# Statistics of the first eight key groups: f32 sums on VectorE and squares on ScalarE in place of narrow matmuls

**Profile.** The page is one execution under the profiler, slowest core; times in us unless marked ns, Lnnn a source line. Parts: engine busy times, 40 slices in busy tenths (PEclk is TensorE's granted clock), DMA queues, the critical chain, the costliest instruction groups (busy, mean ns, idle before and its releaser), DMA issues.

```text
span 2936.3 us, 42283 instructions; the slowest of 8 cores (2925.6 to 2936.3 us)
## 1 busy us (share of the span) xinstructions
PE 2758.7 (94%) x13448; PEld 1195.2 (41%) x13716; DVE 1325.8 (45%) x2218; ACT 1296.9 (44%) x1330; POOL 126.0 (4%) x244
## 2 busy tenths in 40 slices
PE   3999999998898999999999999999999998999999
PEld 3444444443343433333343434334444454544444
DVE  6221111214877777776767676661221133312111
ACT  6101010103788988888888989990000021100000
POOL 0000000000000000000000001001001000011000
PEclk9999999999999999999999999999999999999999
DMA  9977777756130303030312101509877869478832
GB/s 264 143 115 111 108 113 117 112 85 106 25 58 1 58 1 58 1 58 1 58 19 40 30 1 26 91 1 177 176 160 140 162 175 217 134 144 183 175 97 72
DMA packets 77028, 280.07 MB, mean 95 GB/s; under 512 B 8720, under 2 KB 9104, under 8 KB 62864
## 3 DMA queue, kind: packets, MB, share of 16 engines
q0 software_dynamic: 33616, 176.24, 37.8%
q1 hardware_dynamic: 38592, 84.33, 10.1%
q10 hardware_dynamic: 4608, 16.78, 2.0%
HBM read 417.89 MB, written 33.55 MB: 154 GB/s over the span
## 4 chain that ended last, share of the span: by engine, by line
PE 68%; ACT 11%; DVE 8%; DMA 6%; issue 5%; ACTq 0%; DVEq 0%; SPq 0%; another core or an unknown queue 0%
PE big L585 25%; PE big L421 15%; ACT uring L681 10%; PE big L500 9%; PE bank L514 7%; DMA xres<-xown 4%; PE big L397 2%; PE bank L399 2%; PE bank L360 2%; DVE tsum L859 2%; DVE tsum L863 2%; PE bank L469 1%; PE bank L479 1%; DMA qr<-xown 1%; DVE kwork L785 1%
## 5 line engine op out<-in xcount | busy, mean ns | idle before, releaser
L681 ACT ACTIVATE uring<-big,shift 128x1024 bf16<-128x1024 f32 (+1 forms) x1056 | 1114.3, 1099 | 153.7 <-PE big L500 114.4
L500 PE MATMUL big<-qr,KV 128*128 128x512 bf16 x2037 | 623.3, 380 | 42.0 <-ACT uring L681 31.4
L585 PE MATMUL big<-xnT,qr 128*128 128x512 bf16 x2754 | 613.6, 380 | 6.7 <-DVE xsum L1010 3.3
L514 PE MATMUL bank<-uring,KV 128*128 128x512 bf16 x2030 | 611.3, 379 | 7.9 <-DVE qr L906 5.2
L421 PE MATMUL big<-xnT,wq 128*128 128x512 bf16 x1988 | 450.2, 381 | 14.6 <-DVE xnT L778 6.5
L585 PEld LDWEIGHTS big<-xnT,qr 128*128 128x128 bf16 x2816 | 275.0, 98 | 333.0 <-issue 6.6
L1010 DVE TENSOR_TENSOR xsum<-big,xres 128x512 f32<-128x512 f32 x128 | 88.5, 692 | 545.0 <-DMA xres<-xown 230.3
L859 DVE TENSOR_TENSOR tsum<-uring 128x1024 bf16<-128x1024 bf16 x341 | 234.9, 689 | 217.6 <-ACT uring L681 215.2
L500 PEld LDWEIGHTS big<-qr,KV 128*128 128x128 bf16 x2080 | 172.2, 97 | 387.3 <-issue 291.2
L514 PEld LDWEIGHTS bank<-uring,KV 128*128 128x128 bf16 x2080 | 202.1, 97 | 255.6 <-issue 12.6
L421 PEld LDWEIGHTS big<-xnT,wq 128*128 128x128 bf16 x2048 | 197.4, 98 | 256.8 <-issue 30.9
(11 more groups left out here) (122 smaller groups left out, 1644.8 us busy)
## 6 DMA issues: line engine op xcount, KB each, us to landing
wq<-wqh POOLq DMA_DIRECT2D x32, 1024.0 KB, 10.0
xnT<-xt POOLq DMA_DIRECT2D x32, 1024.0 KB, 9.5
xnT<-woh POOLq DMA_DIRECT2D x48, 512.0 KB, 24.4
xnT<-wbh POOLq DMA_DIRECT2D x40, 512.0 KB, 26.1
qr<-xown SPq DMA_DIRECT2D x8, 2048.0 KB, 21.7
qr<-xt POOLq DMA_DIRECT2D x16, 1024.0 KB, 11.7
xe<-xt POOLq DMA_DIRECT2D x16, 1024.0 KB, 11.7
xres<-xown SPq DMA_DIRECT2D x64, 256.0 KB, 10.3
```

The costliest lines, as they stand in the source:

```text
L500: ins = t.matmul(to, key_tile(j), qr[:, 4096 + e * 512:4096 + (e + 1) * 512], start=True, stop=not masks)
L514: ins = t.matmul(ppv[e % 2], value_tile(j), u_t(b, 1, i), start=(j == 0), stop=(j == e))
L585: ins = t.matmul(yps[n % NB], raw3[:, tt, c * 128:(c + 1) * 128], ws[s % 3][:, c * 512:(c + 1) * 512], start=(c == 0), stop=(c == 31 and s ...
L681: s.activation(u_t(b, len(tiles)), big[b % 2][:, 0:n], AF.Exp, bias=shift[:], scale=SCALE).then_inc(a_exp, 1)
```

**Timings so far.**

| | us |
|---|---|
| median of 3 runs | 2939.33 |
| lowest, highest of them | 2934.13, 3294.15 |
| profiled execution, its own time | 2937.9 |
| its span on the slowest core | 2936.3 |
| spans of the 8 cores | 2925.6 to 2936.3 |
| PE busy in that span | 2758.7 (94%) |
| DVE, ACT busy in it | 1325.8 (45%), 1296.9 (44%) |

**Reference program.**

```python
# x: 1 x 8192 x 4096, f32; 32 query heads share one key head and one value head, HEAD_DIM 128
def _layernorm(x, axis=-1, eps=1e-5):
    m = jnp.mean(x, axis=axis, keepdims=True)
    v = jnp.var(x, axis=axis, keepdims=True)
    return (x - m) / jnp.sqrt(v + eps)
# attention on xn = _layernorm(x), causal
q, k, v = x @ wq, x @ wk, x @ wv
probs = softmax(where(causal, q k^T / sqrt(128), -inf))
x = x + (probs @ v) @ wo
# then x = x + ffn(_layernorm(x)): base product, bias, top-2 of 8 low-rank experts
```

**Change tried.** For the first eight groups the narrow matmuls go. Chunk by chunk (128x512), VectorE adds x to an f32 accumulator and ScalarE squares it into an f32 buffer, whose content VectorE adds to a second accumulator. One f32 matmul with a matrix of 1/4096 on each accumulator gives mean and mean square. The accumulators and the square buffer lie in the space of the masks and of the former squares; the masks and the selection matrix are loaded later, and `mean_w` shares the place of `sel`. A buffer `xe` is loaded again once projections, squares and sums have read it. The later groups keep the narrow matmuls. Left out of the diff below are the declarations of semaphores, the waits for the later loads, and the shifted counts of the later groups.

```diff
         masks = left(held, "masks", [128, 1024], BF16)
+        accs = masks[:].bitcast(F32)
...
+        sqf, accx = kwork[:, 0:1024].bitcast(F32), kwork[:, 1024:2048].bitcast(F32)
...
         sel = right(pk, "selsb", [128, 256], F32)
+        mean_w = sel[:, 0:128]
...
                 def mean(g):
-                    t.wait_ge(a_st, g + 1)
+                    if g >= NEARLY:
+                        t.wait_ge(a_st, g - NEARLY + 1)
+                        if g == NEARLY:
+                            t.wait_ge(c_sel, 16)
+                        t.matmul(kvb, sel[:, 0:128], kA[:], start=True, stop=True).then_inc(p_mu, 1)
+                        return
+                    t.wait_ge(d_ax, 32 * (g + 1))
                     if g == 0:
                         t.wait_ge(a_S, 1)
-                    t.matmul(kvb, sel[:, 0:128], kA[:], start=True, stop=True).then_inc(p_mu, 1)
+                    else:
+                        t.wait_ge(a_vt, g)
+                    t.matmul(kvb, mean_w, kA[:], start=True, stop=True).then_inc(p_mu, 1)
 
                 def mean_square(g):
                     if g >= NEARLY:
                         t.wait_ge(a_mu, g + 1)
-                    t.matmul(stat_bank(g), sel[:, 128:256], kA[:], start=True, stop=True).then_inc(p_ex, 1)
+                        t.matmul(stat_bank(g), sel[:, 128:256], kA[:], start=True, stop=True).then_inc(p_ex, 1)
+                        return
+                    t.wait_ge(d_as, 32 * (g + 1))
+                    if g >= 1:
+                        t.wait_ge(d_var, g)
+                    t.matmul(stat_bank(g), mean_w, kC[:], start=True, stop=True).then_inc(p_ex, 1)
...
@@ -391,19 +410,17 @@
                     if q == 0 and g >= 2:
                         t.wait_ge(d_kr, g - 1)
                         t.wait_ge(d_vr, g - 1)
-                    for part in (2 * q, 2 * q + 1):
-                        for c in range(4 * part, 4 * part + 4):
-                            x = xe[j % 2][:, (c % 8) * 512:(c % 8 + 1) * 512]
-                            k = t.matmul(kps[g % 2], wkv_early(c, 0), x,
-                                         start=(c == 0), stop=(c == NCHUNK - 1))
-                            v = t.matmul(vps[g % 2], wkv_early(c, 1), x,
-                                         start=(c == 0), stop=(c == NCHUNK - 1))
-                        if part == 7:
-                            k.then_inc(p_k, 1)
-                            v.then_inc(p_v, 1)
-                        if part == 0 and g >= 1:
-                            t.wait_ge(d_var, g)
-                        stat_part(g, part, xe[j % 2])
+                    for c in range(8 * q, 8 * q + 8):
+                        x = xe[j % 2][:, (c % 8) * 512:(c % 8 + 1) * 512]
+                        k = t.matmul(kps[g % 2], wkv_early(c, 0), x,
+                                     start=(c == 0), stop=(c == NCHUNK - 1))
+                        v = t.matmul(vps[g % 2], wkv_early(c, 1), x,
+                                     start=(c == 0), stop=(c == NCHUNK - 1))
+                    if q == 3:
+                        k.then_inc(p_k, 1)
+                        v.then_inc(p_v, 1)
+                    else:
+                        v.then_inc(p_eq, 1)
...
+                def early_squares(j, r):
+                    if r == 0:
+                        s.wait_ge(c_xe[j % 2], 16 * (j // 2 + 1))
+                    if 8 * j + r >= 1:
+                        s.wait_ge(d_as, 8 * j + r)
+                    s.activation(sqf, xe[j % 2][:, r * 512:(r + 1) * 512], AF.Square,
+                                 bias=0.0, scale=1.0).then_inc(a_sqf, 1)
+
                 def copy_stats(g):
-                    s.wait_ge(p_st, g + 1)
-                    if g >= 1:
-                        s.wait_ge(d_v, g)
+                    s.wait_ge(p_st, g - NEARLY + 1)
+                    s.wait_ge(d_v, g)
                     s.copy(kA[:], stat_bank(g)).then_inc(a_st, 1)
...
                 for hid in range(2, 64):
+                    now = EARLY_QUARTER.get(hid)
+                    if now is not None:
+                        for r in range(4):
+                            early_squares(now, r)
                     copy_query(hid)
...
                     if j is not None and j % 4 == 3:
                         copy_values(j // 4)
-                    j = EARLY_QUARTER.get(hid)
-                    if j is not None and j % 4 == 3:
-                        copy_stats(j // 4)
+                    if now is not None:
+                        for r in range(4, 8):
+                            early_squares(now, r)
...
+                def early_sums(j, r):
+                    g, q, k = j // 4, j % 4, 8 * j + r
+                    x = xe[j % 2][:, r * 512:(r + 1) * 512]
+                    first, last = q == 0 and r == 0, q == 3 and r == 7
+                    if r == 0:
+                        v.wait_ge(c_xe[j % 2], 16 * (j // 2 + 1))
+                    if k >= 1:
+                        v.wait_ge(d_ax, k)
+                    if last and g >= 1:
+                        v.wait_ge(d_v, g)
+                    if first:
+                        v.tensor_copy(accx, x).then_inc(d_ax, 1)
+                    else:
+                        v.tensor_tensor(kA if last else accx, accx, x, OP.add).then_inc(d_ax, 1)
+                    v.wait_ge(a_sqf, k + 1)
+                    if k >= 1:
+                        v.wait_ge(d_as, k)
+                    if first:
+                        v.tensor_copy(accs, sqf).then_inc(d_as, 1)
+                    else:
+                        v.tensor_tensor(kC if last else accs, accs, sqf, OP.add).then_inc(d_as, 1)
...
                 def variance(g):
                     v.wait_ge(a_mu, g + 1)
+                    v.wait_ge(p_ex, g + 1)
                     v.tensor_tensor(kC[:], kB[:], kB[:], OP.mult).then_inc(d_mm, 1)
                     v.wait_ge(d_mm, g + 1)
-                    v.wait_ge(p_ex, g + 1)
                     v.tensor_tensor(kC[:], stat_bank(g), kC[:], OP.subtract).then_inc(d_var, 1)
...
                 for hid in range(2, 64):
+                    now = EARLY_QUARTER.get(hid)
+                    if now is not None:
+                        for r in range(4):
+                            early_sums(now, r)
                     j = EARLY_QUARTER.get(hid - 1)
                     if j is not None and j % 4 == 3:
                         g = j // 4
@@ -831,11 +888,9 @@
                         scaled_mean(g)
                         keys(g)
                         values(g)
-                    j = EARLY_QUARTER.get(hid)
-                    if j is not None:
-                        v.wait_ge(c_xe[j % 2], 16 * (j // 2 + 1))
-                        squares(j // 4, 2 * (j % 4), xe[j % 2])
-                        squares(j // 4, 2 * (j % 4) + 1, xe[j % 2])
+                    if now is not None:
+                        for r in range(4, 8):
+                            early_sums(now, r)
...
+                g.memset(mean_w, 1.0 / D).then_inc(g_const, 1)
...
                 def load_early(j):
                     if j >= 2:
-                        g.wait_ge(p_sq, 2 * j - 2)
+                        old = j - 2
+                        if old % 4 == 3:
+                            g.wait_ge(p_v, old // 4 + 1)
+                        else:
+                            g.wait_ge(p_eq, 3 * (old // 4) + old % 4 + 1)
+                        g.wait_ge(a_sqf, 8 * old + 8)
+                        g.wait_ge(d_ax, 8 * old + 8)
                     g.dma_start(xe[j % 2], xt[j // 4][:, (j % 4) * 4096:(j % 4 + 1) * 4096]).then_inc(
                         c_xe[j % 2], 16)
...
             def sp(s):
                 s.dma_start(ident[:], ident_in).then_inc(c_setup, 16)
-                s.dma_start(diagneg[:], diag_in).then_inc(c_setup, 16)
-                s.dma_start(padneg[:], pad_in).then_inc(c_setup, 16)
-                s.dma_start(sel[:], sel_in).then_inc(c_setup, 16)
...
+                s.wait_ge(d_as, 32 * NEARLY)
+                s.dma_start(diagneg[:], diag_in).then_inc(c_mask, 16)
+                s.dma_start(padneg[:], pad_in).then_inc(c_mask, 16)
+                s.wait_ge(p_ex, NEARLY)
+                s.dma_start(sel[:], sel_in).then_inc(c_sel, 16)
```

More of the change, by code:

```diff
@@ L294, in build_nc @@
             d_sq, p_sq, p_eq, p_vq = sem("d_sq"), sem("p_sq"), sem("p_eq"), sem("p_vq")
+            a_sqf, d_as, d_ax, c_mask, c_sel = (sem(n) for n in ("a_sqf", "d_as", "d_ax", "c_mask", "c_sel"))
             p_st, a_st, p_mu, a_mu, p_ex = (sem(n) for n in ("p_st", "a_st", "p_mu", "a_mu", "p_ex"))
@@ L313, in after_setup @@
             def after_setup(e):
-                e.wait_ge(c_setup, 64)
-                e.wait_ge(g_const, 3)
+                e.wait_ge(c_setup, 16)
+                e.wait_ge(g_const, 4)
             def after_attention(e):
@@ L354, in stat_part @@
                 def stat_part(g, part, xs):
-                    t.wait_ge(d_sq, 8 * g + part + 1)
```

(17 more changed lines are left out.)

**Effect.** Faster: a run takes 1.6% less time than it did.

| | before | after |
|---|---|---|
| median of 4 runs, us | 2937.18 | 2892.21 |
| lowest, us | 2934.13 | 2890.1 |
| profiled execution, its own time, us | 2937.9 | 2890.1 |
| its spans by core, us | 2925.6 to 2936.3 | 2876.5 to 2888.6 |

The ratio is 0.9841, 95% interval 0.9822 to 0.9859: 45 us less. One of the four runs of each kernel was slow (3294 and 3239 us), and the ratio leaves it out.

A forecast was written before the change was run, and what follows sets the result against it. TensorE was taken as the bound of the early groups: 52 to 55 us of narrow matmuls removed, less 3 to 5 us for handover waits, leaves about 49 us, the added work hidden. Forecast 2891 us, range 2880 to 2922.

The forecast's parts named there:

- What bounds the stage: First eight key groups' projections: TensorE bounds, busy 98.61 of 100 us, against VectorE 24.38 and ScalarE 10.70.
- The size of what is removed: TensorE, early groups: 64 blocks of eight narrow matmuls leave, 52 to 55 us, all on the path.
- The 0.81 us block: First block read on TensorE's timeline: 1.03 us from last value to next key matmul, less a 0.22 us step.
- The 0.86 us: Second block of narrow matmuls read on TensorE's timeline: 311.89 - 310.81 - 0.22 us.
- What is taken off for handovers: Early groups: 3 to 5 us of waits at handovers taken off, about 49 us remain.
- The added chain: VectorE and ScalarE, early groups: 1.5 us a step, 57 us a group against TensorE's 66; fits thinly.
- The strongest other way: Single square buffer: a step takes 2 us, not 1.5; no gain, kernel about 2950 us; no separate chance given.

**Why the prediction was right, and where its sum was off.**

**The cause.** The kernel took 2892.2 us instead of 2937.2 (ratio 0.9841, 0.9822 to 0.9859) because 512 narrow matmuls left TensorE, which is busy some 98 of 100 us while the early groups are projected, and what replaced them fits beside it on VectorE and ScalarE. Shown from both sides: with seven eighths of them left out of the kernel before, and nothing added, the kernel took 33 us less; with all of them put back into the changed kernel as useless work, the gain was gone (1.0001, 0.9971 to 1.0031) and the stage, from the first projection of the early groups to the last query matmul, grew from 548.4 to 588.9 us on core 1.

**What bounds the stage: right.** The forecast took TensorE as the bound, before and after. After the change it is still busy 98.4 of 100 us, with VectorE at 68 and ScalarE at 40.

**The size of what is removed: too large.** The forecast gave a block of eight narrow matmuls 0.81 to 0.86 us, 52 to 55 us in all. In the trace of the kernel before, 30 of the 32 blocks in the middle of a quarter cost 0.63 to 0.64 us on core 1, and so do most at its end. Both of the forecast's readings came from one quarter of core 2. The 0.81 us block was read rightly, but it is no usual one: it starts late, as on core 1 only two of the 32 in the middle of a quarter do, this one and one other. VectorE has just ended a group's statistics there, and the squares that the block needs are ready only at 307.38 + 1.22 = 308.60 us, 0.34 us after the last value matmul has started. VectorE's timeline on core 2:

```profile
306.71 0.75 DVE L816 SCALAR_TENSOR_TENSOR vT<-kwork,negS 128x512 bf16<-128x512 f32 x1 [0.17 <-DVE kwork L812]
307.38 1.22 DVE L785 TENSOR_TENSOR kwork<-qr 128x2048 bf16<-128x2048 bf16 x1
```

The 0.86 us came from a missing record: the run of query matmuls behind it reads x31 where a half has 32, so its first matmul is not in the trace and its start is read one step of 0.22 us too late. In the same quarter of core 1, where the record is there, the block costs 311.80 - 310.95 - 0.22 = 0.63 us. TensorE's timeline:

```profile
310.95 0.38 PE L399 MATMUL bank<-qr,KV 128*128 128x512 bf16 x1
...
311.80 0.61 PE L421 MATMUL big<-xnT,wq 128*128 128x512 bf16 x2
```

The sum over the 64 blocks of core 1 is 46.0 us: 64 x 0.64 = 41.0, then 0.4 for the two late ones, and 4.6 because the last block of each group takes 1.20 us, once 1.36. There TensorE's queue waits until the narrow matmuls have drained, before it signals that the sums are ready. The changed kernel has no such wait: with the narrow matmuls put back but the wait still gone, the stage stayed 4.8 us below that of the kernel before.

The Trainium skill, "TensorE: Matmul & The Clock Gate", part 3 on packing small matmuls, says that matmuls in different column tiles run at the same time and start about 4 ns apart. The traces agree: four narrow matmuls start within 0.01 us. Two rounds of four at 0.22 us would be 0.43 us and the block takes 0.63 to 0.64: going from full width to narrow and back costs about 0.2 us together.

**What is taken off for handovers: right in size, in one place.** The forecast took off 3 to 5 us. Two waits for query weights cost 4.6 to 4.9 us on cores 0, 2, 4 and 7, and one wait 1.1 to 2.4 us on cores 1, 3, 5 and 6. The queue of loads waits for a quarter's squares, and the weights behind it are issued 0.5 us after that quarter's load and share the DMA engines with it: they took 16 us from issue to landing, against 10.8 in the median. On core 7 the second wait, 3.9 us, was followed by a lower granted clock. Busy times by stretch on that core, columns as in the view of stretches above:

```profile
402.00:411.00 9.00, 8.69 (x35) 3.70 (x36) 3.26 (x6) 1.44 (x3) 0.00 (x0) 0.83 1.01 163
411.00:420.00 9.00, 9.00 (x43) 4.11 (x42) 4.57 (x7) 2.83 (x5) 0.53 (x1) 1.00 0.33 61
```

Its next half of queries took 8.42 us, where a half in the same view takes 7.07 elsewhere: 1.35 us more. Cores 0 and 2 lost 1.4 to 1.7 us in the same way after waits of 3.6 and 3.95 us; core 4 waited 3.8 us and lost nothing. The sum on core 7 is then 46.0 - 4.9 - 1.35 = 39.8 us, and 39.9 were measured. With the weights issued first the waits for them went, but on three cores as much came back as waits for the quarters and the sums, and the kernel was not faster (0.9841).

**What the forecast did not have: an earlier start.** The first projection starts 2.2 us earlier (97.1 to 94.9 us in the mean of the cores); in traces of three other kernels with the same start it was 0.6 to 1.6 us. Three small loads no longer stand ahead of the own rows, but moving them alone gave 0.8 us and a ratio of 0.9993 (0.9983 to 1.0003); the rest is open. That the forecast of 2891 us came within 1.2 us of the measured 2892.2 is therefore luck in part: what is removed was taken 6 to 9 us too large, the clock behind the waits and the earlier start were left out, and the kernel before was put at 2939.3 us where the comparison had 2937.2. In the terms of the sum, 49 us were forecast and 45 measured.

**The added chain: it fits, as thinly as was said.** The forecast had 1.5 us for a step and 57 us for a group on VectorE, against 66 us of TensorE. The step is 1.59 us: the square 0.63, its addition 0.69, and 0.27 for two handovers; the addition of x hides beside the square. From the last addition of a group to the first of the next pass 12.5 us on core 7, but in 3.4 of them TensorE has not yet come to the matmul of the mean (the last sum ends at 211.76 us, the matmul starts at 215.13). Where TensorE waited for the sums instead, in the kernel with the longer step, it was 9.6 us. So the chain is 32 x 1.59 + 9.6 = 60 us a group, against 64.1 us from one matmul of the mean to the next on TensorE in the shortest groups and 71.0 in the longest: some 4 us are left in the shortest groups. The chain can also stall on ScalarE's order of work: half of a quarter's squares stand behind the copy of a query half, and on core 7 two additions start 5.0 us apart, at 248.10 and 253.15 us, because ScalarE first waits for TensorE to end that half. In that group the last sum ended only 1.0 us ahead of its matmul (279.39 and 280.4 us). The Trainium skill, "VectorE: DVE Perf Modes", section on the TRN2 errata, gives (N + 151) / 0.96 ns for an f32 addition of two tensors, 691 ns for 512 columns; the trace has 692.

**The strongest other way: real, and not far.** The forecast said that at 2 us a step the gain would be lost and the kernel take about 2950 us. With one more VectorE operation a step took 2.20 us and the kernel 2993.85 us, beside 2950.07 us for the kernel before in the same session: TensorE then waits 7 us for the sums at every group, and runs at a granted clock of 0.90 to 0.95 besides. So, by one run of each, 0.6 us on a step of 1.59 turns a gain of 1.6% into a loss of 1.5%. A step of 2.0 us was not run; as an estimate, 8 groups of 32 x 2.0 + 9.6 us would take 589 us, nearly the 594 of the stage before, which is what the forecast said of it.

**What to carry to other kernels.**

Before a cost is multiplied by a count, read it from many of its occurrences, and count the matmuls in the rows on both sides: x31 where the code has 32 means that the start is read one step late. Work moved off a full engine is worth its time there plus the waits that went with it, as long as the chain that replaces it fits the period of the stage with its handovers; compare per period, not by busy share (68% busy here was 60 us of chain in periods of 64 to 71 us). A load that waits for a slower chain holds up every load issued behind it in its queue, but to put the urgent one first only helps if the other one has slack.

**What the runs showed of the hardware.**

- Eight matmuls of 32 columns between full-width ones cost 0.63 to 0.64 us, in 54 of 64 blocks on core 1 of the kernel before and in all 64 of the changed kernel with the blocks put back, where two rounds at the full-width step of 0.22 us would be 0.43 us.
- One handover between ScalarE and VectorE, from the end of an operation to the start of the one on the other engine, cost about 0.13 us: 1.59 us a step less 0.63 and 0.69, for two.
- A wait of 3.9 us in a stretch that was otherwise full was followed by a granted clock of 0.83 over the next 9 us, which cost 1.35 us. Waits of 3.6 and 3.95 us on two other cores did the same, one of 3.8 us on a fourth did not; after waits of 0.6 to 2.4 us the clock stayed at 1.00.
